# Two serial chains interleaved in a gated attention block on eight cores

**Profiler page.** How to read it: one execution, slowest core, us unless ns; L and a number is a source line. 1 busy time by engine, 2 the same in 40 slices (tenths; PEclk the granted TensorE clock), 3 DMA queues, 4 the chain that set the end, 5 groups by cost and what they waited for, 6 DMA issues and landing times. The chain is left out here.

```text
span 175.7 us, 2927 instructions; the slowest of 8 cores (168.6 to 175.7 us)
## 1 busy us (share of the span) xinstructions
PE 138.1 (79%) x994; PEld 75.2 (43%) x994; DVE 133.9 (76%) x255; ACT 106.4 (61%) x178; POOL 113.2 (64%) x106
## 2 busy tenths in 40 slices
PE   4097766787898896699799999789886697888840
PEld 1020111142232552298645259459653674456420
DVE  4088899699998899935766869994999993873760
ACT  2526485775496170376636129699298699999410
POOL 3548999895679487005955733929999459559400
PEclk9999999999999999889855999999999699999995
DMA  3999999999999810000000008356082285586694
GB/s 101 256 304 321 321 352 343 347 338 299 331 296 330 335 43 0 0 0 0 4 0 0 0 4 330 149 231 250 2 366 112 123 354 242 239 330 269 272 379 190
DMA packets 7429, 35.86 MB, mean 204 GB/s; under 512 B 884, under 2 KB 1909, under 8 KB 3702
## 3 DMA queue, kind: packets, MB, share of 16 engines
q1 hardware_dynamic: 7414, 35.67, 56.2%
HBM read 18.89 MB, written 16.78 MB: 203 GB/s over the span
## 5 line engine op out<-in xcount | busy, mean ns | idle before, releaser
L355 POOL TENSOR_TENSOR prods<-xs,wq_all 128x512 f32<-128x512 f32 x40 | 50.0, 1285 | 15.6 <-DVE scores L770 8.4
L420 ACT ACTIVATE ring<-xs 128x1024 f32<-128x1024 f32 x32 | 32.2, 1049 | 21.9 <-DMA xs<-x 21.9
L398 POOL TENSOR_TENSOR xs<-xs,prods 128x512 f32<-128x512 f32 x21 | 28.6, 1372 | 16.2 <-DVE xs L936 11.7
L770 DVE TENSOR_REDUCE scores<-prods 128x64 f32<-128x1024 f32 x32 | 38.0, 1209 | 1.2 <-POOL prods L355 1.1
L927 DVE SCALAR_TENSOR_TENSOR xs<-bank,gate,xs 128x512 f32<-128x512 f32 x36 | 26.1, 744 | 8.4 <-ACT gate L498 4.1
L481 ACT ACTIVATE ring<-bank,wcol,ucol 128x512 f32<-128x512 f32 x36 | 26.4, 773 | 8.7 <-PE bank L695 5.4
L695 PE MATMUL bank<-ident,xs 128*128 128x128 f32 x144 | 23.8, 303 | 2.6 <-ACT ring L481 2.3
L730 PE MATMUL bank<-ident,ring 128*128 128x128 f32 x144 | 22.3, 290 | 4.5 <-DVE xs L927 4.4
L568 PE MATMUL bank<-ring,ones 128*32 128x512 f32 x128 | 18.1, 640 | 7.4 <-ACT ring L420 7.4
L907 DVE CUSTOM_DVE_ANT_0 junk<-xs,bank,wk_all 128x512 bf16<-128x512 f32 x28 | 20.8, 742 | 2.0 <-DVE tdot L907 1.7
L730 PEld LDWEIGHTS bank<-ident,ring 128*128 128x128 f32 x144 | 16.9, 148 | 11.5 <-DVE xs L927 6.6
(11 more groups left out here) (133 smaller groups left out, 162.5 us busy)
## 6 DMA issues: line engine op xcount, KB each, us to landing
xs<-x SPq DMA_DIRECT2D x15, 1024.0 KB, 20.7
out<-xs SPq DMA_DIRECT2D x14, 1024.0 KB, 4.4
out<-xs SPq DMA_DIRECT2D x8, 256.0 KB, 3.8
xs<-x SPq DMA_DIRECT2D x2, 512.0 KB, 5.7
wv<-ch_wv_w SPq DMA_DIRECT2D x1, 512.0 KB, 34.0
wz<-ch_wz_w SPq DMA_DIRECT2D x1, 512.0 KB, 31.2
wq<-sp_wq_w SPq DMA_DIRECT2D x1, 512.0 KB, 19.1
wv2t<-sp_wv_w_t SPq DMA_DIRECT2D x1, 512.0 KB, 19.2
```

Source lines behind the costliest of these rows:

```text
L355: g.tensor_tensor(prods[:, n % 2 * QUAD + t, :], xs[:, image, q * QUAD + t, :], wq_all[:], ALU.mult).then_inc(multiplied, 1)
L398: g.tensor_tensor(dst, dst, shift_slot(n), ALU.add).then_inc(shifted, 1)
L420: s.activation(ring[:, at:at + 2, :], xs[:, image, q * QUAD + 2 * half:q * QUAD + 2 * half + 2, :], ACT.Square).then_inc(squared, 1)
L770: v.tensor_reduce(scores[:, image, first:first + 2, 0:GROUPS], prods[:, at + 2 * pair:at + 2 * pair + 2, :].rearrange("p t (g e) -> p t g ...
```

**Timings so far.**

| | before |
|---|---|
| time, median of 3 (lowest to highest) | 178.24 us (177.29 to 179.21) |
| time of the profiled execution, and its span | 177.74 us, 175.7 us |
| granted TensorE clock, mean over the span | 0.941 |
| busy TensorE, VectorE, ScalarE, GpSimd | 138.1, 133.9, 106.4, 113.2 us |
| moved by DMA | 35.86 MB, mean 204 GB/s |

**Reference program.**

```python
x = x + block(_gn(x))                      # _gn: group norm, 32 groups of 16 channels
# block, per image (n = 4096 tokens, c = 512, c2 = 256), on y = _gn(x):
ch_wq = softmax(y @ ch_wq_w + ch_wq_b, axis=tokens)          # (n, 1)
ch_wz = ((y @ ch_wv_w + ch_wv_b).T @ ch_wq) @ ch_wz_w + ch_wz_b
channel_weight = sigmoid(layernorm(ch_wz) * ln_gamma + ln_beta)   # one row of c
channel_out = channel_weight * y
q = softmax(mean_tokens(channel_out @ sp_wq_w + sp_wq_b))    # one row of c2
spatial_weight = sigmoid((channel_out @ sp_wv_w + sp_wv_b) @ q)   # one number a token
result = spatial_weight * channel_out
```

**Patch.**

- `chain` is built per image, c for image 0 and C for image 1, with buffers of its own per image; image 1's first steps use another PSUM bank, and the means lie in the bank of the sums.
- The row w is made on GpSimd as u times a row of negative group means, in place of four transposes and a copy by ScalarE. The softmax's division moves behind the product with the weights. The centring of a weight is a stream of its own on ScalarE (w).
- The kinds of the tiles: 36 turned (a) as before; gained in PSUM (b) 10 to 3, made on GpSimd (c) 11 to 7, direct (d) 7 to 18.
- In image 1 GpSimd forms 22 score products in place of 20, and the score sums take one tile in place of two.
- The discarded output of the row dot has two buffers in place of one. All four orders are new.

```diff
--- before.py
+++ after.py
...
 KINDS = (
-    ("aaaa", "bccd", "aaaa", "bbcd", "aaaa", "bccd", "aaaa", "bbcd"),
-    ("aaaa", "bccd", "aaaa", "bbcd", "aaaa", "bccd", "aaaa", "aaaa"),
+    ("dddd", "aaaa", "aaaa", "bccd", "dddd", "bddd", "aaaa", "aaaa"),
+    ("aaaa", "ccdd", "ccdd", "aaaa", "aaaa", "bcdd", "aaaa", "aaaa"),
 )
 TURNED = [(i, q) for i in range(IMAGES) for q in range(QUADS) if KINDS[i][q] == "aaaa"]
 LAID = [(i, q) for i in range(IMAGES) for q in range(QUADS) if KINDS[i][q] != "aaaa"]
 
-POOLED = (3, 2, 3, 2, 3, 2, 3, 2)
+POOLED = ((3, 2, 3, 2, 3, 2, 3, 2), (3, 3, 3, 2, 3, 3, 3, 2))
+
+ADDED = (2, 1)
 
 
...
 PLANS = dict(
     pe=(
-        "17L c L c L c 4L c L t 8c 2L c L c L c 2L c 2L t 2c 2t c t 2c t c 2t x 2c x b c 2t x c x b 8c b c 2b c t c t "
-        "b c 2t 2b x 2c 2t x c b 2c 2b c b 2t x 2t x b 2t x b x 3b 2t 2b 2t b x b 2t x 2t x b x 3b 2t b 2t x 2b x 2b "
-        "2t b x b x 4b"
+        "17L c L 2c 5L c L t 8c 2L c 2L c L c 2L c L t C 2c 2C c 2t c t x c x C 2t 8C t C b x C x b C 2b C t b 2t b "
+        "2C 2b C t C x t C x 2t b t b t x b x b t b 2t b x b x 2b 2t 2b 2t b t x t x 2t 2b x t x 2b t b 2t 2b x t b x "
+        "2t b t 2b x b x 4b"
     ),
     dve=(
-        "21L c 2L c L c 4L c 2L 2c L c 10L c 3L c 4L c L c 2L c L c 3L c L 6c 2r c r h r c f 2c m c f h 4r e 3r f c "
-        "2f r c m e r c m c f r c f c f 2r m c e c h c f c e 2f c r f 2r m 2r h r f m 2r f h e 2f r f m r 2f r f r e "
-        "h f m f m h 3f e f m 2f h 4f h 4f"
+        "22L c L c L c 4L c L c 4L c 15L c 5L c 5L c 2L C c L c C c L C L c 4L c 3L c C c C h 2r C 3r 3e r e r C f 2r "
+        "e C h r f r C f C f r C f C m f r C r 2f C 2e C e 2r C h e r f e f r e h 2f e f m r f 2r f h e 2f e 2f r f "
+        "3r e h r e 2f 2r h 3f m e 2f e f h 4f h 4f"
     ),
     act=(
-        "18L c 6L 2c 4L c 4L c 2k 2c 3k c 3k c 2g 4n g n c 2n g n c 2k 2n k 3n k 2n c 2k g 4n 2c k g k 3n c 2k n g n "
-        "2k g 3n g 2n g 2k n 2k 4n 2k g 2n 2k g 2n g 4n g 2k n 2k 4n g 2n 2k g 2k 2g"
+        "18L c 6L 2c 4w 4L c 4L c C 2k 2c 3k g 2C 2k g n C k g n g k n C 2k 4n 2C 2n k g k n g 3k 2g 2k n 2k n g 3n g "
+        "n 2k n 3k g n k n 2k g 2n g 2n g 2k n 2k 3n g k g 3k 2g"
     ),
     pool=(
-        "22L c 18L c 4d c 2d 2m 3s 2d s m c 3s m s m s 5d s d s m 2s 2m 3s m 3s 2m 2s"
+        "21L c 21L c C c 16d C s 2m C 2s 11d s d m s m s 4d m d m 2s 3d m 2s"
     ),
 )
 
...
-        wq_row = sb("wq_row", [1, C])
-        wq_all = sb("wq_all", [P, C])
+
+        wq_all = gate_parts = sb("wq_all", [P, C])
         wq_group = sb("wq_group", [GROUPS, GROUP])
         wq_sum = sb("wq_sum", [GROUPS, 1])
-        gate_parts = sb("gate_parts", [P, QUAD * P])
+        token_sums = sb("token_sums", [P, C])
         partial = sb("partial", [P, C])
-        junk = sb("junk", [P, C], BF16)
+        wq_row = partial[0:1, :]
+        junk = sb("junk", [P, 2, C], BF16)
         wv = sb("wv", [P, J, D])
         wz = sb("wz", [P, H, C])
         wq2 = sb("wq2", [P, J, D])
...
-        gs = sb("gs", [P, 2 * GROUPS])
-        neg_mean = sb("neg_mean", [GROUPS, 1])
-        mean_sq = sb("mean_sq", [GROUPS, 1])
-        group_var = sb("group_var", [GROUPS, 1])
...
+        gs = sb("gs", [P, IMAGES, 2 * GROUPS])
+        neg_mean = sb("neg_mean", [GROUPS, IMAGES])
+        mean_sq = sb("mean_sq", [GROUPS, IMAGES])
+        group_var = sb("group_var", [GROUPS, IMAGES])
+        rs_one = sb("rs_one", [GROUPS + 1, IMAGES])
...
+        early = (small, square_ps[1])
...
+        def mean_at(image):
+            return sum_ps[image][:, 0:J]
+
+        def shift_at(image):
+            return sum_ps[image][:, GROUPS:2 * GROUPS]
...
-                        for t in range(POOLED[q]):
+                        for t in range(POOLED[image][q]):
                             pool.wait_ge(loaded[image][q], 16)
                             if n == 0 and t > 1:
                                 pool.wait_ge(loaded_rest, 16)
                             if n > 1:
 
-                                pool.wait_ge(scored, PAIRS * (n - 2) + t // 2 + 1)
+                                pool.wait_ge(scored, QUAD * (n - 2) + t + 1)
                             g.tensor_tensor(prods[:, n % 2 * QUAD + t, :], xs[:, image, q * QUAD + t, :], wq_all[:],
                                             ALU.mult).then_inc(multiplied, 1)
                             yield
 
-            def chain():
-                for image in range(IMAGES):
-                    pool.wait_ge(ev["var"], image + 1)
-                    g.tensor_tensor(rs_one[0:GROUPS, :], group_var[:], halves[0:GROUPS, :], ALU.pow
-                                    ).then_inc(ev["rs"], 1)
-                    yield
-                    pool.wait_ge(ev["z_var"], image + 1)
-                    g.tensor_tensor(zrstd[:], zvar[:], halves[:], ALU.pow).then_inc(ev["z_rstd"], 1)
-                    yield
+            def chain(image):
+                pool.wait_ge(ev["var"], image + 1)
+                g.tensor_tensor(rs_one[0:GROUPS, image:image + 1], group_var[:, image:image + 1], halves[0:GROUPS, :],
+                                ALU.pow).then_inc(ev["rs"], 1)
+                yield
+                pool.wait_ge(ev["z_var"], image + 1)
+                g.tensor_tensor(zrstd[:], zvar[:], halves[:], ALU.pow).then_inc(ev["z_rstd"], 1)
+                yield
+
+                pool.wait_ge(ev["row"], image + 1)
+                pool.wait_ge(ev["shift_stat"], image + 1)
+                g.tensor_tensor(rows[:, image, W_ROW, :].rearrange("p (g e) -> p g e", e=GROUP),
+                                rows[:, image, U_ROW, :].rearrange("p (g e) -> p g e", e=GROUP),
+                                shift_stat[:, image, :].unsqueeze(2).to_broadcast([P, GROUPS, GROUP]), ALU.mult
+                                ).then_inc(ev["shift_row"], 1)
+                yield
 
             def direct():
                 for n, (image, q, t) in enumerate(DIRECT):
-                    pool.wait_ge(ev["row"], 2 * image + 2)
-                    pool.wait_ge(scored, PAIRS * QUADS * IMAGES)
+                    pool.wait_ge(ev["shift_row"], image + 1)
+                    pool.wait_ge(scored, TILES * IMAGES)
                     if n >= DIRECTS:
                         pool.wait_ge(finished_d, n - DIRECTS + 1)
                     dst = direct_slot(n)
...
+                s.activation(token_sums[:], sum_ps[image][:], ACT.Copy).then_inc(ev["sums_x"], 1)
+                yield
+                act.wait_ge(ev["y_cent"], image + 1)
+                s.activation(shift_stat[:, image, :], shift_at(image), ACT.Copy).then_inc(ev["shift_stat"], 1)
+                yield
...
+                act.wait_ge(ev["row_ps"], image + 1)
+                s.activation(rows[:, image, U_ROW, :], wide[:], ACT.Copy).then_inc(ev["row"], 1)
+                yield
...
+            def centre():
+
+                act.wait_ge(weights_in, 32)
+                for h in range(H):
+                    s.activation(wz[:, h, :], wz[:, h, :], ACT.Copy, accum_out=wz_sum[:, h:h + 1]).then_inc(wz_summed, 1)
+                    yield
+                act.wait_ge(wz_summed, H)
...
-                    pe.wait_ge(ev["sums_x"], image + 1)
-                    if image:
-                        pe.wait_ge(ev["row"], 2 * image)
-                    for j in range(J):
-                        last = mm(wide[:, j:j + 1], partial[:, j * P:(j + 1) * P], mean_sel[:], start=True, stop=True)
-                    last.then_inc(ev["means_ps"], 1)
-                    yield
...
-                    pe.wait_ge(ev["row"], 2 * image + 1)
-                    broad_row(wide, wcol, image).then_inc(ev["row_ps"], 1)
-                    yield
...
+            def chain(image):
+                at = early[image]
+                pe.wait_ge(ev["gs"], image + 1)
+                for k in range(2):
+                    last = mm(at[0:GROUPS, GROUP_AT + k:GROUP_AT + k + 1], gs[:, image, k * GROUPS:(k + 1) * GROUPS],
+                              group_sel[:], start=True, stop=True)
+                last.then_inc(ev["group_ps"], 1)
+                yield
+
+                pe.wait_ge(ev["sums_x"], image + 1)
+                for j in range(J):
+                    last = mm(sum_ps[image][:, j:j + 1], token_sums[:, j * P:(j + 1) * P], mean_sel[:], start=True,
+                              stop=True)
+                last.then_inc(ev["means_ps"], 1)
+                yield
+                if image == 0:
+                    pe.wait_ge(bias_in, 16 * (IMAGES + 1))
+                pe.wait_ge(ev["mean_wq"], image + 1)
+                pe.wait_ge(ev["rs"], image + 1)
+                mm(at[:, ROWS_AT:ROWS_AT + GROUPS], neg_mean[:, image:image + 1].to_broadcast([GROUPS, P]),
+                   spread[0:GROUPS, image, 0:GROUPS], start=True, stop=True)
+                mm(shift_at(image), neg_mean[:, image:image + 1].to_broadcast([GROUPS, P]),
+                   spread[0:GROUPS, image, 0:GROUPS], start=True, stop=True)
```

(154 more changed lines are left out.)

410 lines of the change are left out of this document (163 added, 247 removed).

**Predicted.** VectorE's work after the load was taken to bound the kernel: 62 + 91 + 15 idle = 168 us, less about 2 given back by chain 1's queued small steps: 170 us span, plus 2 makes 172 us, range 165 to 179.

**Outcome.** New time over old: 1.0178, so slower.

The changed kernel takes 182.01 us (median of 4 runs, 181.22 to 182.64) against 178.73 us for the kernel before beside it (177.29 to 179.51): a ratio of 1.0178, with a 95% interval of 1.0102 to 1.0255. The change makes the kernel slower by 1.8%. The ratios here leave out executions in which the cores of one die ran longer at a lower clock, so they can differ a little from the quotient of the medians.

A forecast was written before the change was run, and what follows sets the result against it.

The forecast's parts named there:

- VectorE gets eleven finishes of 1.139 us: VectorE, direct tiles: eleven more finishes at 1.139 us, less seven two-operand products at 0.76 us, 7.2 us more work.
- Image 1's gate 12 to 18 us earlier: Image 1's serial chain: begun beside image 0's with its own buffers, its gate, at 125.4 us, comes 12 to 18 us earlier.
- With half of that idle time gone: VectorE after 62 us: of 30 us idle, half goes as image 1's gate comes early, leaving 15 beside 91 us of work.
- GpSimd's idle time after the load can be used: GpSimd after the load: idle time is filled with direct tiles' work, so the first store comes earlier, near 90 us.
- eleven more tiles need no gate for GpSimd's part: Direct tiles on GpSimd: eleven more can have GpSimd's part done before their image's gate, using its idle time after the load.
- The way named for a slower end: GpSimd, 80 us after 62 us, paces image 0's stores, VectorE waits in order, chains delay each other: 181 us; slower, chance 0.13.

**Why the prediction was wrong.**

The prediction said 172 us (165 to 179), faster; the kernel measured 182.01 us against 178.73, slower by 1.8%.

**The main cause.** The eighteen direct tiles, seven before, make the time from the gate of image 1 (the second key_bias) to the end 4.8 us longer: 54.7 us in place of 49.9, medians over the eight cores, whose ranges (54.5 to 55.1 and 49.1 to 50.3) do not touch. A direct tile takes two GpSimd passes over 512 columns and a VectorE finish with both operands in SBUF, and these two slow each other: the finish takes 1.408 us on average and GpSimd's second pass 1.458, where they take 0.74 and 1.27 alone. With GpSimd's second pass cut to 64 of 512 columns, and every order kept, the time after the gate fell to 50.5 us and the kernel to 176.1 us, a ratio of 0.9875 to the kernel before. With the finish reading PSUM in place of GpSimd's product it fell to 51.0 us and the kernel to 177.11 us. The kernel before, timed beside these two, took 178.17 us at nearly the same clock of TensorE. Either half of the cost taken away is enough to undo the loss. The two are not to be added: with either gone, the time after the gate is near what the kernel before had, 50 us, and another limit stands there, which was not looked for. The changed kernel with seven direct tiles in place of eighteen was not run, so the interleaved chains have no measurement of their own.

**"VectorE gets eleven finishes of 1.139 us."** The mechanism was right and the size was off. The 1.139 us was the mean of seven that were of two sorts, as the kernel before shows (ns min/median/max), and as four of the seven show that ended after 124 us (count, busy us, mean ns):

```profile
L944 DVE SCALAR_TENSOR_TENSOR xs<-prods,gate,xs x7: 735/883/1781, 99.2 to 155.5; 128x512 f32<-128x512 f32 x7
```

```profile
L944 DVE SCALAR_TENSOR_TENSOR xs<-prods,gate,xs 128x512 f32<-128x512 f32 x4 | 5.7, 1435 | 3.3 <-ACT gate L510 3.3
```

The same finish in the changed kernel, and GpSimd's second pass before and after it:

```profile
L960 DVE SCALAR_TENSOR_TENSOR xs<-prods,gate,xs x18: 734/1624/1817, 94.3 to 163.4; 128x512 f32<-128x512 f32 x18
```

```profile
L380 POOL TENSOR_TENSOR prods<-prods,rows x7: 1264/1278/1282, 82.1 to 132.9; 128x512 f32<-128x512 f32 x7
L406 POOL TENSOR_TENSOR prods<-prods,rows x18: 1263/1598/1618, 83.7 to 161.7; 128x512 f32<-128x512 f32 x18
```

Alone such a finish takes 0.74 us, beside GpSimd up to 1.8. In the changed kernel GpSimd is busy 64.2 of the 71 us from 94 to 165 us, most finishes are of the long sort, and the mean of 18 is 1.408 us: 18 x (1.408 - 1.139) = 4.8 us more than was priced. GpSimd's second pass, priced like the first at 1.268 us, measured 1.458, and 18 x 0.19 = 3.4 us more. The prediction took the first price from a mean of short and long finishes, and the second from passes none of which had been slowed.

**"Image 1's gate 12 to 18 us earlier."** This step failed outright. The second gate is at 123.2 us in place of 121.9 (medians over the cores), and with zeros loaded in both kernels, so that no core was at 0.81 of the clock, at 121.1 in place of 121.3. Chain 1, the serial steps of image 1, does begin early, but what holds it afterwards was left out. First, image 0's gate was 6.6 us later (88.1 in place of 81.5), and with zeros 87.5 in place of 81.1. That the interleaved steps share the engines is a likely reason. A half clock is another: from 78 to 84 us TensorE was granted 0.50 to 0.57 of its clock in all eight cores of the changed kernel, with zeros 0.50 to 0.54, and 1.0 in the kernel before. Neither was tested. Second, each engine runs a fixed order: a step of chain 1 on VectorE stood behind direct finishes of image 0 that waited for GpSimd. With three quarters of image 1's weighted sum left out, some 6 us of TensorE's work, TensorE waited 4.5 us for that step and the gate came at 124.6 us, no earlier. How much of the hold is VectorE's order and how much TensorE's work stays open. The prediction had read TensorE's 33.7 busy of 38 us and the serial chains, and drew from the latter that the chain had slack to win; the former said that there was little room to put more beside it.

**"With half of that idle time gone."** VectorE's work after 62 us was forecast as 91 us and measured 93.4; GpSimd's was forecast as 80 and measured 81.8. In sum the work was sized well, though the finishes alone were 4.8 us dearer, so the rest of VectorE's work came out some 2 us cheaper. The idle time was assumed: 15 us were to be left, and 24.6 us were (118 us less 93.4). It hung on the early gate and fell with it.

**"GpSimd's idle time after the load can be used."** That failed too. From 62 to 100 us GpSimd is busy 19.8 us, 21.1 before, and the first store, forecast near 90 us, is issued at 97.9 us (median over the cores) in place of 102.1. Only three direct tiles fit ahead of the gate, as there are three slots, and a slot is free when VectorE has finished its tile, which needs the gate. So GpSimd once stood 5.1 us for VectorE's first finish ahead of its next product. That eleven more tiles need no gate for GpSimd's part holds for three at a time.

**The clock,** which the prediction did not speak of, is a smaller part. In the profile all eight cores of the changed kernel fall to 0.81 of the full clock near 54 us and stay there but for stretches at 0.5; the profile of the kernel before shows no such stretch. With zeros in place of x, 0.81 appears in no core, the second gate comes 2.1 us earlier, and the time after it stays 54.7 us. By the Trainium skill, "TensorE: Matmul & The Clock Gate", section "Seeing it yourself", a peak-current limit takes the clock to 13/16 under dense matmuls on several cores and depends on the data; the traces agree, 0.81 with random data and not with zeros. The change is not what it needs: in a later set of executions the kernel before ran with all eight cores at a mean clock of 0.80 to 0.87 in 12 of 13 and took 178.17 us; the changed kernel's profile has means of 0.82 to 0.85. What decides between the levels is open. With the load stage of image 1 as before, six of eight cores kept clear of 0.81, and in these too the time after the second gate was 53.6 to 54.8 us; that kernel took 180.69 us.

**The way named for a slower end,** GpSimd pacing the stores of image 0 with VectorE waiting in order, and 181 us, was close in its mechanism and its time; it was given the smaller chance. Only the place was another: the loss lies behind the gate of image 1. There the chain of waits of the changed kernel's slowest core, from the gate at 125.5 us to 152 us, is nearly all GpSimd's own passes one behind the other; from there to the end at 180 us it runs through VectorE, TensorE and ScalarE. Its start:

```profile
125.36 1.23 POOL prods L402
126.59 0.04 issue
126.63 0.04 POOLq L400
126.67 1.60 POOL prods L406
128.27 1.23 POOL prods L402
```

**What to carry to other kernels.**

Price an operation that moves to GpSimd or VectorE as it runs beside a busy other one, not by its mean in a profile where the other was often idle: look at the smallest and the largest duration, not at the mean alone. Here 0.74 and 1.8 us were both there, and a finish that reads one operand from PSUM was free of it.

Before a second serial chain is put beside a first, ask on each engine what stands in the fixed order ahead of its small steps and what that waits for. And work "ahead of a gate" is bounded by the slots that hold it until the gate opens.

When all cores run the same program, read one event's time in each and the time from it to the end. Here the spans of one execution scattered by 7 us, while the stretch after the gate scattered by 1.2 us and showed 4.8 us clearly.

**What the runs showed of the hardware.**

- VectorE's finish with two SBUF operands and GpSimd's passes held each other up: 1.408 and 1.458 us on average together, 0.747 and 1.272 us when one of VectorE's operands was in PSUM. The hold-up shows as longer durations, not as idle time.
- The clock had a third value beside full and half, 0.81. In the changed kernel all eight cores had it with random data and none with zeros, and no core went back to the full clock once it had been there. TensorE's busy time was 137.5 us with zeros and 152.5 us with it, and the second gate came only 2.1 us later.
- Less work for TensorE gave no time: behind a standstill of 4.5 us its clock fell to 0.50, and 16 products of chain 1 took 3.64 us in place of 2.35 at 0.81.
